# M in four quarters, the first eight tiles transposed by TensorE, two query groups ahead of N

**Profiler page.** One profiled execution on the slowest core, in us unless ns is written; L12 is line 12 of the kernel. 1 busy time (PEld: TensorE's weight loads), 2 busy tenths in 40 slices (PEclk: granted clock), 3 DMA queues, 4 the chain that ended last, 5 costly groups with the idle time before them and its releaser, 6 DMA issues.

```text
span 1738.8 us, 27319 instructions; the slowest of 8 cores (1731.0 to 1738.8 us)
## 1 busy us (share of the span) xinstructions
PE 1697.7 (98%) x8491; PEld 773.8 (45%) x8491; DVE 970.7 (56%) x1758; ACT 654.7 (38%) x846; POOL 312.6 (18%) x950
## 2 busy tenths in 40 slices
PE   5899999999999999999999999999999999999997
PEld 2444444444444444444444444444444444444443
DVE  3557775555522455555565656666666565554554
ACT  3343333333323334333344334434443343442351
POOL 0321111111100111211121222222222212111111
PEclk9999999999999999999999999999999999999999
DMA  9989899977532335565465575688754545544442
GB/s 288 261 211 277 227 223 230 243 156 155 121 91 53 62 96 119 143 126 119 106 163 106 138 171 127 179 207 212 169 124 121 124 121 123 113 99 100 96 106 63
DMA packets 356256, 259.69 MB, mean 149 GB/s; under 512 B 280657, under 2 KB 313809, under 8 KB 352018
## 3 DMA queue, kind: packets, MB, share of 16 engines
q1 hardware_dynamic: 308786, 182.76, 48.4%
q10 hardware_dynamic: 47328, 75.19, 13.2%
HBM read 122.63 MB, written 67.11 MB: 109 GB/s over the span
## 4 chain that ended last, share of the span: by engine, by line
PE 90%; DMA 3%; DVE 2%; SPq 2%; issue 1%; ACT 1%; POOL 1%; DVEq 0%; POOLq 0%; ACTq 0%
PE O L460 25%; PE S L438 25%; PE F L490 12%; PE S L361 12%; PE F L395 6%; PE O L395 6%; PE F L494 2%; DMA wst<-wv 1%; DMA wst<-wk 1%; DMA hT<-h 1%; PE F L460 1%; PE X L473 1%; PE O L381 1%; SPq L853 1%; SPq L958 1%
## 5 line engine op out<-in xcount | busy, mean ns | idle before, releaser
L438 PE MATMUL S<-hT,Gq 128*128 128x512 bf16 (+3 forms) x2304 | 466.8, 361 | 1.1 <-ACT SA L837 1.1
L460 PE MATMUL O<-V,PT 128*128 128x512 bf16 x2048 | 452.3, 379 | 0.0
L837 ACT ACTIVATE SA<-S,cq 128x512 f32<-128x512 f32 (+3 forms) x288 | 186.1, 651 | 523.4 <-PE S L438 501.1
L438 PEld LDWEIGHTS S<-hT,Gq 128*128 128x128 bf16 x2304 | 221.3, 98 | 246.5 <-issue 1.6
L460 PEld LDWEIGHTS O<-V,PT 128*128 128x128 bf16 x2048 | 200.4, 98 | 241.6 <-issue 0.4
L361 PE MATMUL S<-hT,M 128*128 128x512 bf16 x1024 | 231.1, 379 | 0.7 <-ACT Gst L805 0.7
L490 PE MATMUL F<-W,h2T 128*128 128x512 bf16 x992 | 226.5, 381 | 0.2 <-DVE xr L702 0.2
L649 DVE TENSOR_REDUCE st<-SA 128x1 f32<-128x512 f32 (+3 forms) x288 | 174.2, 633 | 65.2 <-ACT SA L837 58.3
L788 ACT ACTIVATE h<-xr,stA 128x1024 bf16<-128x1024 f32 x60 | 74.4, 1240 | 240.3 <-DVE junk L584 222.3
L846 ACT ACTIVATE P<-SA,st 128x1280 bf16<-128x1280 f32 (+13 forms) x104 | 142.3, 1369 | 59.0 <-DVE st L658 56.0
L361 PEld LDWEIGHTS S<-hT,M 128*128 128x128 bf16 x1024 | 100.1, 98 | 121.4 <-issue 1.1
(11 more groups left out here) (139 smaller groups left out, 1307.6 us busy)
## 6 DMA issues: line engine op xcount, KB each, us to landing
xr<-x SPq DMA_DIRECT2D x128, 512.0 KB, 5.9
y<-xr ACTq DMA_DIRECT2D x63, 512.0 KB, 2.9
g_scr<-Gst ACTq DMA_DIRECT2D x64, 256.0 KB, 4.4
Gq<-g_scr SPq DMA_DIRECT2D x64, 256.0 KB, 3.5
v_scr<-V ACTq DMA_DIRECT2D x8, 1024.0 KB, 8.2
h_scr<-hT SPq DMA_DIRECT2D x8, 1024.0 KB, 8.8
hT<-h_scr ACTq DMA_DIRECT2D x8, 1024.0 KB, 6.4
V<-v_scr ACTq DMA_DIRECT2D x8, 1024.0 KB, 7.7
```

The source lines that it names most:

```text
L438: mm = t.matmul(out=SR[(j + 2) % 3][:, 0:wd], lhsT=Gq[:, (i % 3) * 1024 + dc * 128:(i % 3) * 1024 + (dc + 1) * 128], rhs=hT[:, sl * 4096 + ...
L460: mm = t.matmul(out=values_pair(i)[:, hh * 512:(hh + 1) * 512], lhsT=PT[:, (i % 2) * 4096 + blk * 128:(i % 2) * 4096 + (blk + 1) * 128], r ...
L837: s.activation(out=SA[:, c * 512:c * 512 + wd], in_=SR[(j + 2) % 3][:, 0:wd], func=AF.Abs, bias=cq[:, seq * 32 + tile:seq * 32 + tile + 1] ...
```

**Starting point.**

| What | Value |
|---|---|
| median of 3 runs (lowest, highest) | 1740.83 us (1739.81, 1743.57) |
| the profiled execution, and its span | 1740.33 us, 1738.8 us |
| TensorE busy | 1697.7 us (98%), 8491 matmuls |
| first matmul starts | in the window 8 to 12 us |
| ScalarE: norm of one tile (L788) | 1240 ns |
| ScalarE: eviction of one G chunk (L805) | 675 ns |
| granted TensorE clock, mean of a core | 0.996 to 0.998 |

**Computes.**

```python
q = x @ Wq.T + bq                      # x is layer-normed first
k = x @ Wk.T + bk
v = x @ Wv.T + bv
scores = (q @ k.T) / sqrt(1024)
sign_mask = sign(scores) + (scores == 0)
masked = where(causal, scores * sign_mask, -inf)   # |scores|
out = softmax(masked) @ v @ Wo.T + bo
...
w = simulate_quantize_int4(kernel)
y = x @ w + bias + (x @ a) @ b
```

**Modification.** M is made in four quarters (rows in two halves by columns in two halves), and Wq and Wk are loaded in the same order by column halves. Eight tiles of x are loaded straight behind the weights (before: four). The first eight tiles of h are transposed by TensorE, eight 128x128 transposes each, into bfloat16 PSUM banks and copied to hT by VectorE and ScalarE. G of two groups is made before bo and N. From the third group on, V runs one group behind G; V of the first tile waits for the rows of N one by one. Loads of Wv stay in SyncE's queue, those of Wo go to ScalarE's; the stores of the first group's G go to SyncE's. The scores of stage B's first tile, and their maximum, come before the last V.

```diff
+    for k in range(8):
+        out.append(("WL", k, 0))
+        if k % 2:
+            out.append(("GS", k // 2))
+    out.append(("BO",))
+    out += [("X", n) for n in range(8, 12)]
+    out += [("WL", k, 1) for k in range(3)] + [("H", 4), ("H", 5), ("J", 0), ("J", 1)]
+    for c in range(8):
+        out.append(("G", 0, c))
+        if c < 5:
+            out.append(("WL", c + 3, 1))
+        if c < 2:
+            out.append(("H", 6 + c))
+        elif c < 6:
+            out += [("PT", c + 2), ("C", c - 2, 1), ("C", c + 2, 1)]
+    out += [("J", n) for n in range(2, 8)]
+    out += [("C", k, 0) for k in range(8)] + [("G", 1, c) for c in range(8)]
     out.append(("bo",))
     for c in range(8):
         out.append(("N", c))
         if c < 2:
-            out += [("L", 4 + 2 * c), ("L", 5 + 2 * c)]
+            out += [("L", 8 + 2 * c), ("L", 9 + 2 * c)]
         else:
-            out += [("H", c + 2), ("T", c + 2), ("X", c + 6)]
+            out += [("H", c + 6), ("T", c + 6), ("X", c + 10)]
         if c >= 3:
-            out.append(("J", c + 1))
+            out.append(("J", c + 5))
         if c >= 5:
-            out.append(("L", c + 3))
+            out.append(("L", c + 7))
         if c >= 4:
             out.append(("FK", 11 - c))
     for k in range(4):
+        out.append(("V", k))
         if k < 3:
-            out += [("H", 10 + k), ("L", 11 + k)]
+            out += [("H", 14 + k), ("L", 15 + k)]
         if k == 0:
...
+    out += [("V", n) for n in range(NA - 4, NA - 1)] + [("S", 0), ("V", NA - 1)]
...
+            def merge(k, c, hh):
+                mm = t.matmul(out=MB[c % 4 + 4 * hh], lhsT=wqb[:, k * 1024 + c * 128:k * 1024 + (c + 1) * 128],
+                              rhs=wkb[:, k * 1024 + hh * 512:k * 1024 + (hh + 1) * 512], start=(k == 0), stop=(k == 7))
+                if k == 7:
+                    mm.then_inc(m_d, 1)
+
             for k in range(8):
                 t.wait_ge(castq_d, k + 1)
                 t.wait_ge(castk_d, k + 1)
-                for c in range(8):
-                    mm = t.matmul(out=MB[c], lhsT=wqb[:, k * 1024 + c * 128:k * 1024 + (c + 1) * 128],
-                                  rhs=wkb[:, k * 1024:k * 1024 + 512], start=(k == 0), stop=(k == 7))
-                    if k == 7:
-                        mm.then_inc(m_d, 1)
+                for c in range(4):
+                    merge(k, c, 0)
             for k in range(8):
-                for c in range(8):
+                t.wait_ge(castk_d, 9 + k)
+                for c in range(4):
+                    merge(k, c, 1)
+            for k in range(8):
+                t.wait_ge(castq_d, 9 + k)
+                for c in range(4, 8):
                     if k == 0:
-                        t.wait_ge(m_evv if c % 2 else m_eva, c // 2 + 1)
-                    mm = t.matmul(out=MB[c], lhsT=wqb[:, k * 1024 + c * 128:k * 1024 + (c + 1) * 128],
-                                  rhs=wkb[:, k * 1024 + 512:k * 1024 + 1024], start=(k == 0), stop=(k == 7))
-                    if k == 7:
-                        mm.then_inc(m_d, 1)
+                        t.wait_ge(m_evv if c % 2 else m_eva, c // 2 - 1)
+                    merge(k, c, 0)
+            for c in range(4, 8):
+                t.wait_ge(m_evv if c % 2 else m_eva, c // 2 + 1)
+                for k in range(8):
+                    merge(k, c, 1)
+            first_t(t, 0)
+            first_t(t, 1)
             t.wait_ge(bias_d, 4)
-            t.wait_ge(m_evv, 5)
+            t.wait_ge(m_eva, 5)
...
+            first_t(t, 2)
             pair_free(t, 0)
             for hh in range(2):
+                if hh:
+                    first_t(t, 3)
                 for k in range(8):
                     mm = t.matmul(out=O[:, hh * 512:(hh + 1) * 512], lhsT=bkB[:, k * 128:(k + 1) * 128],
                                   rhs=wqb[:, k * 1024 + hh * 512:k * 1024 + (hh + 1) * 512],
@@ -331,8 +404,8 @@
             mm.then_inc(u_d, 1)
             for step in ASTEPS:
                 tensor_a(t, *step)
...
+        def first_t(t, n):
+
+            t.wait_ge(h_d, n + 1)
+            if n == 0:
+                t.wait_ge(idb_d, 1)
+                t.wait_ge(m_evv, 6)
+            elif n == 1:
+                t.wait_ge(m_eva, 6)
+            elif n < 4:
+                t.wait_ge(m_eva, 8)
+                t.wait_ge(m_evv, 8)
+            else:
+                tp_free(t, (0, 2, 3, 4)[n - 4])
+            for dc in range(8):
+                mm = t.transpose(out=TP[n][:, dc * 128:(dc + 1) * 128], in_=hs(n)[:, dc * 128:(dc + 1) * 128], identity=identb[:])
+            mm.then_inc(tp_d, 1)
+
...
+            if kind == "PT":
+                first_t(t, a)
+            elif kind == "S":
+                scores(t, a)
...
+                if c == 0 and a < 2:
+                    tp_free(t, 4 * a + 2)
+                    tp_free(t, 4 * a + 3)
+                elif c == 0:
                     for k in range(4):
-                        t.wait_ge(hx_tr[k], 16 * (a + 1))
+                        t.wait_ge(hx_tr[k], 16 * (a - 1))
...
-                if n == 0:
-                    t.wait_ge(n_ev, 8)
                 for dc in range(8):
+                    if n == 0:
+                        t.wait_ge(n_ev, dc + 1)
                     for hh in range(2):
...
+            for i in range(4):
+                cast_q(v, i, 0)
+            m_evac_v(v, 1, 0)
...
+            cast_q(v, 0, 1)
+            cast_q(v, 1, 1)
+            m_evac_v(v, 1, 1)
+            m_evac_v(v, 3, 1)
+            cast_q(v, 2, 1)
+            cast_q(v, 3, 1)
+            v.tensor_copy(out=identb[:], in_=identf[:]).then_inc(idb_d, 1)
+            stats(v, 0)
+            m_evac_v(v, 5, 0)
+            m_evac_v(v, 7, 0)
+            stats(v, 1)
+            m_evac_v(v, 5, 1)
+            stats(v, 2)
+            stats(v, 3)
+            m_evac_v(v, 7, 1)
+            first_t_evac(v, 1)
             v.wait_ge(gc_d, 1)
             v.tensor_scalar_mul(out=g0[:], in0=S0[:, 0:9], scalar1=1.0 / 32.0).then_inc(gc_ev, 1)
+            stats(v, 4)
+            stats(v, 5)
+            first_t_evac(v, 3)
+            stats(v, 6)
+            stats(v, 7)
             v.wait_ge(u_d, 1)
             v.tensor_scalar_mul(out=u[:], in0=O[:], scalar1=1.0 / 32.0).then_inc(u_ev, 1)
             for step in ASTEPS:
                 vector_a(v, *step)
...
+        def first_t_evac(e, n):
+
+            e.wait_ge(tp_d, n + 1)
+            g = AORD[n // 4][1]
+            dst = hT[:, g * 4096:(g + 1) * 4096].rearrange("p (dc j) -> p dc j", dc=8)[:, :, (n % 4) * 128:(n % 4 + 1) * 128]
+            src = TP[n].ap().rearrange("p (dc j) -> p dc j", dc=8)
+            if n % 2:
+                e.tensor_copy(out=dst, in_=src).then_inc(tp_evv, 1)
+            else:
+                e.activation(out=dst, in_=src, func=AF.Identity, scale=1.0).then_inc(tp_eva, 1)
 
...
+            for i in range(4):
+                cast_k(s, i, 0)
+            cast_k(s, 0, 1)
+            m_evac_s(s, 0, 0)
+            m_evac_s(s, 2, 0)
+            for i in range(1, 4):
+                cast_k(s, i, 1)
+            m_evac_s(s, 0, 1)
+            m_evac_s(s, 2, 1)
+            m_evac_s(s, 4, 0)
+            m_evac_s(s, 6, 0)
+            m_evac_s(s, 4, 1)
+            ln1(s, 0)
+            ln1(s, 1)
+            m_evac_s(s, 6, 1)
+            ln1(s, 2)
+            first_t_evac(s, 0)
+            ln1(s, 3)
+            first_t_evac(s, 2)
             for step in ASTEPS:
                 scalar_a(s, *step)
-            for i in range(-1, NB + 1):
-                if 0 <= i + 1 < NB:
+            s.wait_ge(v_d, NA)
...
+            elif kind == "GS":
+                sp.wait_ge(g_ev, 2 * a + 2)
+                g_store(sp, 0, a)
...
+            for i in range(4):
                 for j, wn in enumerate(("wq", "wk")):
-                    sp.dma_start(out=wst[:, (2 * k + j) * 1024:(2 * k + j + 1) * 1024],
-                                 in_=w_h[wn][k * 128:(k + 1) * 128, :]).then_inc(w_ld[2 * k + j], 16)
-            for n in range(4):
+                    sp.dma_start(out=part(i, j, 0), in_=w_h[wn][0, i]).then_inc(w_ld[2 * i + j], 16)
+            for i in range(4):
+                sp.dma_start(out=part(i, 1, 1), in_=w_h["wk"][1, i]).then_inc(kh_ld[i], 16)
+            for i in range(4):
+                sp.dma_start(out=part(i, 0, 1), in_=w_h["wq"][1, i]).then_inc(qh_ld[i], 16)
+            for n in range(8):
                 xa_load(sp, n)
```

More of the change, by code:

```diff
@@ L26, in a_steps @@
 def a_steps():
[L30 to L34, removed]
+    out = []
+    for k in range(8):
[15 more added lines that the diff above has]
+    out += [("C", k, 0) for k in range(8)] + [("G", 1, c) for c in range(8)]
     out.append(("bo",))
@@ L48, in a_steps @@
     for k in range(4):
+        out.append(("V", k))
         if k < 3:
-            out += [("H", 10 + k), ("L", 11 + k)]
+            out += [("H", 14 + k), ("L", 15 + k)]
         if k == 0:
```

(220 more changed lines are left out.)

25 lines of the change are left out of this document (9 added, 16 removed).

**Effect.** The kernel now needs 0.6% less time.

The changed kernel takes 1730.39 us (median of 4 runs, 1729.33 to 1732.18) against 1741.12 us (4 runs, 1739.81 to 1743.57) for the kernel before. The ratio is 0.994 with a 95% interval of 0.9928 to 0.9953: faster by 10.7 us. The forecast was 1730.4 us.

The account below looks back on a forecast made before the run. TensorE, busy 1697.7 of 1738.8 us, was taken to bound the kernel. Gains of 16.4 us less 3.5 us of transposes and 2.5 us of stalls left 10.4 us net: 1730.4 us, between 1725 and 1737 us.

Parts of the forecast that it names:

- Only a quarter of M behind the last load: In M, only the last 32 matmuls, not 64, must follow the last load; saves about 7 us.
- The wait for Wv goes: Before N, TensorE's 4.9 us wait for Wv should go, as a second G of 13.8 us stands in front.
- The slow clock behind that wait: N's first 16 matmuls took 5.60 us against 3.45 at a clock of 0.67; without the wait 2.1 us go.
- The waits before the first V and in the first scores: Before the first V and in the first scores, waits of 1.3 and 1.1 us are covered by other matmuls.
- The 64 transposes on TensorE: Added TensorE work: 64 transposes of 128 columns, estimated at 0.054 us each, costing 3.5 us.
- 2.5 us of new stalls in the first G: In the first G, ScalarE's work exceeds the 13.8 us of matmuls and casts await Wo: TensorE stalls 2.5 us.
- The strongest way to the other side: First G: ScalarE, blocked on Wo, holds evictions; TensorE waits some 12 us, ending near 1746 us; slower given 0.04.

**Why the prediction was right.**

The kernel got faster by 10.7 us, as forecast (1730.4 against 1730.39 us). The main cause: TensorE, which is busy for 98% of the span, has its second group of G (h times M) in front of bo and N (the merge of Wo and Wv), in place of waits for Wo and Wv to be loaded and cast. Moving this G alone back behind N brought the time to 1740.95 us, ratio 1.0011 against 0.994, which is 12.3 us and all of the gain. The second cause is that M, the merge of Wq and Wk, ends earlier: with M in halves and Wq and Wk loaded by full rows again the kernel took 1734.85 us, ratio 0.9977, 6.4 us of the gain. Their sum is above the gain because without both the changed kernel is 7.3 us slower than the kernel before (1745.95 us, ratio 1.0042). The traces account for that, as an estimate: transposes on TensorE 3.6 us, longer waits before bo and N 4.9 us (8.7 against 3.85 on average over the cores), more time at the lower clock 1.5 us, less 2.4 us of later waits, 7.6 us in all.

The steps of the forecast, one by one:

- Only a quarter of M behind the last load, about 7 us. Right that the end of M is on the path, but too large: on the mean core M ended 5.4 us earlier. The forecast let the last load set the end of M. In the changed kernel it does not: TensorE's last wait in M ended at 20.3 to 22.8 us, and it came to the last quarter 2.6 to 4.4 us after the last cast of Wq. What is left behind the first half of the loads, 104 matmuls or 22.4 us, is now longer than the loading.
- The wait for Wv goes, 4.9 us. Right on the core that was read; over the eight cores it had been 1.2 to 5.0 us, 3.85 us on average. What I did not see is that the changed order needs the second G: without it bo and N waited 8.8 us together on average, on seven of eight cores first and longest for Wo (5.7 to 6.2 us, GpSimd's casts behind late loads), then 2.2 to 3.0 us for VectorE's casts of Wv, which stand behind its row sums.
- The slow clock behind that wait, 2.1 us. Right in kind: before, after 4.9 us of idling, the granted clock from 75 to 80 us was 0.50, that is 1.2 GHz, and N's first 16 matmuls took 5.60 us; after the change the engine did not idle before N, the clock was 1.00, that is 2.4 GHz, and they took 3.45 us. Over the cores it was worth 1.4 us.
- The waits before the first V and in the first scores, 1.3 and 1.1 us. Right, gone on all eight cores. These two were not tried apart.
- The 64 transposes on TensorE cost 3.5 us. The size was right: eight took 0.45 us, 3.6 us in all. Booking them as a mere cost was not: with the first eight tiles transposed by DMA instead, in this order, the kernel took 1760.19 us (ratio 1.0144), TensorE waiting 32.3 us for them on the slowest core.
- 2.5 us of new stalls in the first G, on ScalarE's load. This step failed: while both groups of G ran, from 51.6 to 81.0 us, TensorE lost nothing. ScalarE was busy for 18.76 of the 29.4 us. G has three PSUM banks in turn; that they bridge ScalarE's norms and casts is likely, but no run shows it. A stall of the forecast size came elsewhere: near 156 us one core waited 2.5 us for a G eviction, held up on ScalarE by a wait for a DMA transpose that had sat in SyncE's queue for 7.38 us. Two more cores show 0.2 and 1.3 us, five none, and the kernel before had such waits of 0.7 and 1.0 us on two cores.
- The strongest way to the other side, ScalarE blocked by Wo's loads in the first G, did not happen: on none of the eight cores did ScalarE wait for a load of Wo; GpSimd did, 9.9 to 11.9 us in all, before its own casts.

So the mechanisms were right but for the stall, and that the number fits to 0.01 us is luck. On the average core M's term was 1.6 us too large, the wait for Wv about 1 us and the clock 0.7 us, and the stalls 2 us. With the sizes measured the same sum gives about 9.2 us; the mean span fell by 9.7 us and the median of the slowest core by 10.7 us. Counted at the start of N the traces give 5.8 us there, 1.4 us of clock and 2.4 us of later waits, 9.6 us.

**What to carry to other kernels.**

Where one engine is busy nearly all the time, look for independent work that can stand in front of each of its few waits, and count the time at the lower clock behind a wait with it: here 8.8 us of waits and 2.7 us of clock made up nearly all of the 12.3 us. Take such waits from all cores: on the slowest core alone VectorE looked like the cause, on the other seven it was the load and cast of another weight. A stage that is split to start sooner behind its loads gains only until its own remaining work is longer than the loading. Loads and casts that are issued behind a stage move with its end, and then the parts of a change add up instead of absorbing each other. Price a DMA transpose by the traffic and the place in the queue it will have, not by its time in a quiet stretch.

**What was unexpected of the hardware.**

- Four DMA transposes of 128x1024 bfloat16 held their issuing queue for 7.37 us in the kernel before. With eight tiles of x loaded ahead of them and loads of Wo on a second queue they held it for 21.06 us, where four plain loads of twice the bytes had held it for 5.79 us. Between 60 and 65 us that kernel moved 116 GB/s at a DMA share of 1.22; with plain loads, between 20 and 30 us, it moved 348 GB/s at 0.99. The Trainium skill, in "Advanced Engine Details and Errata", section X-Bar Transpose (TRN2), says that transposing DMAs are as fast as plain ones; in these stretches they are not.
- With the second G behind N, VectorE's row sum, which reads two tensors in SBUF, took 1.23 us alone and up to 1.95 us while GpSimd was casting, and GpSimd's cast went from 1.04 to as much as 2.03 us. The Trainium skill, in "SBUF — State Buffer", section "SBUF: two separate sides", has both engines take turns at a shared port pair in just that case; the traces agree in that each is lengthened by the other.
